# Second attention: value products of two key blocks at every second step, with a ring of four probability buffers

### What does this kernel compute?

```python
x = x + 0.5 * _L0_ffn_ref(_layernorm(x), ...)
x = x + _L0_attn_ref(_layernorm(x), ...)
x = x + 0.5 * _L0_ffn_ref(_layernorm(x), ...)
x = x + 0.5 * _L1_ffn_ref(_layernorm(x), ...)
x = x + _L1_attn_ref(_layernorm(x), ...)      # the second attention
x = x + 0.5 * _L1_ffn_ref(_layernorm(x), ...)

def _L1_attn_ref(x, w_qkv, w_proj, b_proj):
    ...
    q = _apply_rope(q, cos, sin)
    k = _apply_rope(k, cos, sin)
    attn = jnp.einsum('bhqd,bhkd->bhqk', q, k) * scale
    attn = jax.nn.softmax(attn, axis=-1)
    out = jnp.einsum('bhqk,bhkd->bhqd', attn, v)
    out = out.transpose(0, 2, 1, 3).reshape(B, L, C)
    return out @ w_proj + b_proj
```

### What does the change do?

`values` is no longer called at every step for the block before. At every even step it is called twice, for the two blocks before, in the same place; at odd steps TensorE goes from the fourth score block straight to the next step's first two. The last two blocks of a tile are taken in step 0 of the next tile, or after the loop for the last tile. The ring `prob` has four buffers in place of two, so that a block's probabilities live until their values are computed. The products and the order of their sum are as before.

```diff
-HP = 2
+HP = 4
...
                     pass2(t, h, 1, first)
                     if scores:
                         pass1(t1, g, j, (3,))
-                    if h > 0:
+                    if h % 2 == 0 and h > 0:
+                        values(t, h - 2, p)
                         values(t, h - 1, p)
-                    elif before is not None:
+                    elif h == 0 and before is not None:
+                        values(before, HEADS - 2, 1 - p)
                         values(before, HEADS - 1, 1 - p)
                     pass1_ahead(t, h + 1, more)
                     late_work(t, p, h, more, before)
...
                     else:
+                        values(t, HEADS - 2, p)
                         values(t, HEADS - 1, p)
                         bank_read("o_all", t * GROUPS + 3)
                         o_rows(t, GROUPS - 1)
```

### What did one profiled run look like?

How to read it: one execution, slowest core, us unless ns; L and a number is a source line. 1 busy time by engine, 2 the same in 40 slices (tenths; PEclk the granted TensorE clock), 3 DMA queues, 4 the chain that set the end, 5 groups by cost and what they waited for, 6 DMA issues and landing times.

```text
span 2570.8 us, 39109 instructions
## 1 busy us (share of the span) xinstructions
PE 2255.7 (88%) x11234; PEld 1574.3 (61%) x11234; DVE 1999.8 (78%) x4669; ACT 1306.8 (51%) x1911; POOL 958.9 (37%) x868
## 2 busy tenths in 40 slices
PE   4499467759859999985999999999999996999999
PEld 3377255537647777763555555555555554777777
DVE  6588577748759999974888888888888884888887
ACT  1188222228724444433666666666666663444444
POOL 6600666320056777751221111211121202565654
PEclk9999665569979999995999999999999998999999
DMA  6243111024268888862122211121112203888897
GB/s 170 91 147 117 44 31 35 18 99 153 97 125 172 185 172 186 173 135 54 57 67 69 60 58 56 53 60 54 57 54 66 69 26 81 178 174 180 175 187 152
DMA packets 142702, 265.92 MB, mean 103 GB/s; under 512 B 21003, under 2 KB 24078, under 8 KB 142334
## 3 DMA queue, kind: packets, MB, share of 16 engines
q1 hardware_dynamic: 134174, 247.44, 40.1%
q0 software_dynamic: 8416, 17.25, 2.6%
HBM read 212.44 MB, written 54.27 MB: 104 GB/s over the span
## 4 chain that ended last, share of the span: by engine, by line
PE 61%; DVE 12%; DMA 7%; ACT 7%; issue 7%; POOL 4%; SPq 1%; POOLq 1%; DVEq 0%; ACTq 0%
PE ps L1882 11%; PE ps L1906 10%; PE ps L1893 9%; PE ps L1626 7%; PE ps L1628 7%; PE ps L1627 6%; DMA gate_rows<-gates_dram 5%; POOL sorted_x L676 3%; DVE m L1328 2%; ACT g L824 2%; PE ps L1640 1%; ACT g_hi L797 1%; PE ps L1633 1%; PE ps L1653 1%; PE ps L1915 1%
## 5 line engine op out<-in xcount | busy, mean ns | idle before, releaser
L1491 DVE TENSOR_REDUCE shift<-ps 128x1 fp32r<-128x512 f32 x1024 | 663.8, 684 | 165.5 <-PE ps L1882 147.7
L942 ACT ACTIVATE prob<-ps 128x1024 f32<-128x1024 f32 x512 | 509.9, 1025 | 363.6 <-PE ps L1893 356.7
L797 ACT ACTIVATE hi<-m 128x512 fp32r<-128x512 f32 x512 | 318.8, 631 | 417.4 <-DVE m L1328 417.3
L628 POOL TENSOR_TENSOR lo<-m,hi 128x512 fp32r<-128x512 f32 x256 | 341.6, 1336 | 309.6 <-ACT hi L797 309.3
L1882 PE MATMUL ps<-k_pad,q_st 128*128 128x512 f32 x1024 | 402.2, 435 | 22.4 <-DMA q_st<-q_dram 11.3
L1328 DVE SCALAR_TENSOR_TENSOR m<-ps,gate_rows 128x512 f32<-128x512 f32 x512 | 334.4, 680 | 91.6 <-DMA gate_rows<-gates_dram 46.4
L1882 PEld LDWEIGHTS ps<-k_pad,q_st 128*128 128x128 f32 x1024 | 179.7, 191 | 266.9 <-DVE shift L1491 227.3
L1893 PE MATMUL ps<-q_sh,k_pad 128*128 128x512 f32 x1024 | 330.1, 404 | 0.0
L1906 PE MATMUL ps<-prob,v_cols 128*32 128x512 f32 x2048 | 272.8, 605 | 0.4 <-ACT prob L942 0.4
L1019 DVE TENSOR_TENSOR lo<-m,hi 128x512 fp32r<-128x512 f32 x256 | 209.0, 816 | 17.2
L1626 PE MATMUL ps<-hi,vals_hl 128*128 128x512 f32 x512 | 209.4, 409 | 0.2
(11 more groups left out here) (216 smaller groups left out, 4008.4 us busy)
## 6 DMA issues: line engine op xcount, KB each, us to landing
gate_rows<-gates_dram SPq DMA_DIRECT2D x256, 512.0 KB, 12.2
w_blk<-w_dram SPq DMA_DIRECT2D x38, 514.5 KB, 3.6
q_st<-q_dram SPq DMA_DIRECT2D x64, 256.0 KB, 2.6
k_dram<-qk_hl SPq DMA_DIRECT2D x48, 256.0 KB, 3.0
q_dram<-qk_hl SPq DMA_DIRECT2D x48, 256.0 KB
k_pad<-k_dram SPq DMA_DIRECT2D x256, 48.0 KB
x_blk<-sorted_x SPq DMA_DIRECT2D x38, 256.0 KB, 3.5
sorted_y<-yb_rows SPq DMA_DIRECT2D x38, 256.0 KB, 2.0
```

Of the source, the lines that this page charges most:

```text
L628: pool.tensor_tensor(m["lo"][:, s], m["m32"][:, s], m["hi"][:, s].bitcast(F32), ALU.subtract).then_inc(sig(ph, "lo_pool"), 1)
L797: return act.activation(o, i, ACT.Copy)
L942: act.activation(prob[:, h % HP, 2 * half:2 * half + 2, :], ps[:, b0:b0 + 2, :], ACT.Exp, scale=SCALE).then_inc(sig(ph, "prob"), 1)
L1491: dve.tensor_reduce(shift[:, g % 2, b, c:c + 1], wide(PASS1 + b % 2), AXX, ALU.max, negate=True).then_inc(sig(ph, "qmax"), 1)
```

### How fast was the old version?

| | |
|---|---|
| median of 3 runs | 2575.45 us (2569.17 to 2576.98) |
| profiled execution | 2572.57 us, span 2570.8 us |
| busy over the span | PE 2255.7 us (88%), DVE 1999.8 us (78%), ACT 1306.8 us (51%), POOL 958.9 us (37%) |
| 1600 to 1800 us, inside the second attention | PE 198.71 us, DVE 167.72 us, ACT 126.72 us, POOL 37.69 us; granted TensorE clock 1.00 |
| chain that ended last | PE 61%, DVE 12%; of it L1882 (`pass1`) 11%, L1906 (`values`) 10%, L1893 (`pass2`) 9% |

### Did it help?

The changed kernel takes 2651.98 us (median of four runs, 2649.96 to 2652.43) against 2575.71 us: ratio 1.03, 95% interval 1.0284 to 1.0317, so 76 us slower. The profiled execution has a span of 2648.2 us at a mean granted clock of 0.93 (before: 2570.8 us, 0.923); from 1400 to 1800 us, inside the second attention, it is 1.00 in both, so the clock has no part in the difference.

What follows compares the result with a forecast made beforehand. VectorE's chain of 7.2 us was taken to bound pairs with a q_sh addition (gain 0.1 us, others up to 0.34). Half of each gives 28 us, half taken off: 2,561 us, range 2,535 to 2,598.

Steps and rivals of the forecast that it cites:

- The saving by fewer switches: Second attention, TensorE: each break between 128-column and 32-column products costs 0.34 us; half of 256 go, at most 44 us.
- The chain of a pair: Second attention, two steps: first score product, six reductions, q_sh addition, hop, 0.33 and 1.85 us make 7.2 against 7.3 now.
- The way in which it could end slower: VectorE's longer dry spell behind the double value block not made up: 0.2 us more for 128 pairs, 2,601 us; slower 0.28.
- The hop of 0.1 us: Second attention: term after VectorE's reductions and q_sh addition, before the last score product and values; about 0.1 us, an estimate.

### Why was the prediction wrong?

The main cause of the measured outcome: the change takes the value products away from the one place of the odd steps where they covered VectorE's reductions. There TensorE now stands held, for 0.91 us in a pair read closely (1.60 us from the fourth score block to the product behind the next two, against 0.69 unheld), and for 1.03 us on average over the 124 pairs with a full set of score blocks, to save 0.34 us of switching in each. In the kernel before, none of 249 step ends was held. The stage grew by 77 us over 128 pairs, 0.60 us a pair. The forecast was 2,561 us; the kernel takes 2,652 us instead of 2,576.

- **The saving by fewer switches: right.** A switch is the step from 128-column products to the 32-column value products and back; each one saved was put at 0.34 us, one in each pair. The block of two takes 1.86 us (forecast 1.85) against 0.99 for a single one. With the reductions cut to a quarter, and the fourth score block moved ahead so that nothing holds TensorE, a pair took 6.63 us instead of 6.97. The Trainium skill ("TensorEngine Tiling (Array Packing)", "Key Properties") says that changing the tiling mode drains TensorE. The traces agree that a change costs time: each one between 128 and 32 columns shows about 0.1 us at the entry (0.33 between starts instead of 0.23) and as much behind the exit (0.57 us for two products instead of 0.46).

- **The chain of a pair: wrong, and this is the step that failed.** The prediction ran it through VectorE alone: six reductions and an addition (`q_sh`) one after the other, then one hop to the last score product and the values, 7.2 us, just under the 7.3 that a pair took before, so that every pair would gain 0.1 to 0.34 us. It took for granted that TensorE's other products find room beside that chain. They don't, since TensorE works its queue in order. In the changed kernel the real chain of the pair is 0.53 us from the first score product to its reduction (1607.72 to 1608.25), then VectorE up to the fourth reduction (to 1611.39, 3.14 us with one rotary product between), then all that TensorE's queue still holds of the pair (the released score block, the projection, two halves of shifted scores, two more score blocks: 2.51 us to 1613.90), and the value block of 1.86: 8.04 us. Within it TensorE waits for VectorE and then VectorE for TensorE, 1.59 us dry at the double block. The two engines' work no longer overlaps there, although neither is busy all the time. (The hop of 0.1 us in the prediction's chain rested on no row; in this pair the weight load follows the end of its reduction after about 0.05 us.)

  The Trainium skill ("TensorE: Matmul & The Clock Gate", "Step-by-step: what each phase is for") says that weight loads may be pulled ahead but matmuls stay in program order. The traces agree: while a score block waits at 1610.79 and 1611.39, the projection behind it, which needs no reduction, starts only at 1611.73.

- **What the value products covered: left out.** The prediction asked what follows a longer value block, and not what follows at the odd steps, where there is none any more. With two banks a score block needs the bank of the block two before it. With the values in every step the next step's first block followed the fourth one after 0.33 + 0.99 = 1.32 us, and the second block, which needs the fourth one's bank, after 1.66 (1620.37 to 1622.03). The fourth block's reduction was done 1.13 us after the block's start (at 1621.50), and fitted under the values. At odd steps the two blocks would now follow after 0.23 and 0.46 us. The share of busy time (TensorE 198.7 of 200 us) could not show that, since the waits lay under the value products.

- **The way in which it could end slower.** The prediction named VectorE's longer dry spell, which would bound every pair, at 0.2 us a pair or 2,601 us. The direction was there, the mechanism and size were not: the dry spell is one link of the chain above, in that the reductions begin only behind the double block, but VectorE alone does not bound the pair. With the reductions' columns cut to a quarter VectorE's whole work is small, and the changed kernel was still 8.7 us slower than the kernel before with the same cut (2570.4 against 2561.7 us): a hold of 0.42 us by latency alone, start of the product to end of the reduction, more than the saving. Moving 0.46 us of TensorE's own work into the hold, with the full reductions, gave 38 us back (2613.8 us). A bound by VectorE's reductions would have given 44 us gain in the first of the two and none in the second.

- **The ring of four buffers.** The prediction gave it no price. With the ring alone the kernel took 2576.3 us in one run beside 2571.8, and its second attention 919.8 us from the first value product to the last, against 920.0: no part of the 77 us by which that stage grew.

What stays open: 127 us of hold less 42 us saved are 85, and the pairs grew by 79; only a part of these 6 us was read. Why the moved products gave 38 us back, and not the 51 us by which the hold became shorter, was not followed either.

### What carries over to other kernels?

Before moving work within an engine's queue, ask what it covered where it stood: between a product that fills a buffer and the product that needs the buffer back, the time to cover is the whole round trip, here 1.13 us from the product's start to the end of its reduction, and an engine that is 99% busy can hide that its waits lie just under other work. In a cycle of two engines in order, add up the chain that alternates between the queues, with everything that stands behind the held instruction, and not each engine's work alone. Fewer switches pay (0.34 us a pair here) only while the cover of the round trip stays.

### What did the runs show of the hardware that was not expected?

A wait for an engine that was idle more than half of the time still cost: with reductions of 0.29 us (128 columns) VectorE was busy 182 of 400 us in the changed kernel, and the hold of a pair was 0.42 us, made of the way from a product's start to the end of its reduction and back (0.78 us to the held block, where two spacings are 0.46) and of a weight load that could no longer run ahead (0.33 us from the held block to the next product instead of 0.23). And 1024 reductions of a quarter of the length, 0.29 instead of 0.68 us each, took only 10 us off the kernel before (2561.7 against 2571.8 us), where TensorE had waited for the full ones only 3.8 of 400 us, since the value products covered them.
